# Gathers issued in parts, each part after a round of VectorE on the chunk ahead

## The chip, the cores and the metric

The kernel runs on one core of a Trainium2 chip. The metric is the device time of one execution in microseconds (us), the median of several runs. The engines are named as in the profile: PE (TensorE), DVE (VectorE), ACT (ScalarE), POOL (GpSimd) and SP (SyncE, which here only issues plain transfers).

## The reference

Four graph layers follow each other on 12,500 nodes of 16 features and 400,000 edges; after each comes a residual sum and a layer norm. The second layer makes two passes over the edges, so there are five passes. Each pass reads the source node's row for every edge, computes a message and sums the messages by destination:

```python
# layer 0: the edge's own 16x16 matrix, from its attributes
h = jax.nn.relu(edge_attr @ W1 + b1)
weights = (h @ W2 + b2).reshape(-1, IN_CH, OUT_CH)
messages = jnp.einsum('ei,eio->eo', node_attr[edge_index[0]], weights)
# layer 1, twice: a weighted row
msg = xw[r] * norm[:, None]
# layer 2: a matrix per relation (230 of them), then an exponential map
msg_tan = jnp.einsum('ei,eio->eo', h_tan[src], rel_weight[etype])
# layer 3: a matrix per relation (90 of them), times an attention term
msg = jnp.einsum('ei,eio->eo', h_src, W_rel[rel_type]) * e
# every pass ends so
out = jax.ops.segment_sum(messages, edge_index[1], num_segments=n_nodes)
```

## The kernel before

The edges are sorted by destination. They are cut into 125 chunks of 25 tiles; a tile is 128 edges, one on each partition. A pass `l` (0 to 4) walks over the 125 chunks in order, with five slots `s` for what a chunk needs (`S = 5`), as 25 turns of a loop with five chunks written out.

The source rows of a chunk come by two ways. `PK[l]` of its 25 tiles (0, 11, 11, 4, 5 in passes 0 to 4) are picked by PE with one-hot products from a table kept on the chip. The other 25, 14, 14, 21, 20 tiles are fetched by POOL, one indirect transfer ("gather") of 128 rows a tile, from a table in device memory into the slot's buffer `deep` (line 602). All gathers of a slot count on one semaphore, `gathered[s]`.

What orders the work around them:

- SP loads a chunk's edge words (`idx` and others) once the chunk five before it is done. Ahead of a chunk's gathers POOL waits for these words (`loaded[s]`) and for nothing else, so it may run up to five chunks ahead of DVE.
- DVE works a chunk off in rounds. In passes 0, 3 and 4 a round is a product at line 1246 (in `matrices`), which reads PE's result in PSUM and adds 1 to `mats_free` at its end; there are 8, 8 and 9 rounds a chunk. In passes 1 and 2 it is a product at line 1405 (in `gcn_pass`), which adds 1 to `picks_free`; there are 4. The reductions at lines 1231 and 1396 follow the products.
- DVE waits once a chunk for all gathers of the chunk (`columns_in`): in pass 0 ahead of round 0, in pass 3 after round 0, in pass 4 after round 1, in passes 1 and 2 after the last round, ahead of line 1414. In passes 1 to 4 the rounds before that wait (the picks) read no gathered row.
- After its rounds a chunk is scanned along the edges (line 1186). SP then stores its running sums, loads the words of a later chunk and, in passes 1 to 4, the broadcast rows of codes from which ACT makes PE's one-hots: `pick_codes` in passes 1 and 2, and `edge_types` (line 474) beside `pick_codes` in passes 3 and 4.
- After a pass POOL waits for all stores, gathers 100 columns of end sums (line 611), DVE makes the next table, and the next pass begins.

Of the kernel before, what the change touches and what calls it, by code (L numbers as in the profile page):

```python
# [50 lines left out]
def build_gnn(nc, x, src, dst, attr, type230, type90, weight, w0a, b0a, w0b, b0b, root0,  # L51
# [10 lines left out]
    CH = 25  # L62
    NCH = TILES // CH
    S = 5
# [16 lines left out]
    PK = [0, 11, 11, 4, 5]  # L81
# [8 lines left out]
    NGR = len(GRP)  # L90
# [3 lines left out]
    PICKED = [1, 2, 3, 4]  # L94
    RPK = max(PK[3:])
    assert max(n * PW[l] * JR for l in (3, 4) for _, n in RGRP[l]) <= 1600
    LOADS = [3, 2, 2, 1, 2]
    NAT = (CH + 7) // 8
    GROUPS = [[(slice(k, CH, 8), len(range(k, CH, 8))) for k in range(8)], None, None] + [
        [(slice(CH - PK[l] + t, CH - PK[l] + t + n), n) for t, n in RGRP[l]] + [(slice(t, t + n), n) for t, n in QUADS] for l in (3, 4)]  # L100
    BANKS = [[(2 * (k % 2), 2) for k in range(8)], None, None, [(4, 4)] + [(4 * (i % 2), 4) for i in range(6)] + [(3, 1)],
             [(0, 3), (3, 2), (5, 2), (0, 2), (2, 2), (4, 2), (6, 2), (3, 2), (7, 1)]]
    MATS = [0, 3, 4]
# [8 lines left out]
    def mat_base(l):  # L112

        return sum(NCH * len(GROUPS[k]) for k in MATS if k < l)

    MFREE = 16
# [24 lines left out]
    def ld_base(l):  # L141

        return 16 * IT * sum(LOADS[:l])

    with ExitStack() as ctx:
# [3 lines left out]
        def sem(name):  # L149
            return ctx.enter_context(nc.semaphore(name))  # L150
# [136 lines left out]
        pool_chunks = sem("pool_chunks")  # L287
# [3 lines left out]
        mats, mats_free = sem("mats"), sem("mats_free")  # L291
# [7 lines left out]
        picks, picks_free = sem("picks"), sem("picks_free")  # L299
# [16 lines left out]
        def gatv(s, l):  # L316
            return (gat if l else gat0)[:, s, 0:CH * GA[l]].rearrange("p (t c) -> p t c", c=GA[l])
# [42 lines left out]
        def _(sp):  # L360
# [68 lines left out]
            def load(l, it, s):  # L429
                k0 = it * (S * CH) + CH * s  # L430
                sp.wait_ge(chunks_done, it * S + (NCH * l + s + 1))
                sp.sem_inc(sp_steps, 1)
                edge_words = [(idx, src, W_SRC)]
                if l <= 2:
                    edge_words.append((wgt, weight, W_WGT))
                with sp.If(resort):
                    of = rect[:, bass.ds(k0, CH), :]
                    for to, _, k in edge_words:
                        o = of[:, :, k:k + 1]
                        sp.dma_start(to[:, s, :].unsqueeze(2), o if to is wgt else o.bitcast(I32),  # L440
                                     allow_slow_non_contiguous=True).then_inc(loaded[s], 16)
                    if l == 0:
                        sp.dma_start(att[:, s, :].rearrange("p (t c) -> p t c", c=C), of[:, :, 0:C]).then_inc(loaded[s], 16)
                with sp.Else():
                    for to, a, _ in edge_words:
                        sp.dma_start(to[:, s, :], e_view(a, k0)).then_inc(loaded[s], 16)
                    if l == 0:
                        sp.dma_start(att[:, s, :].rearrange("p (t c) -> p t c", c=C),
                                     attr.rearrange("(p t) c -> p t c", p=P)[:, bass.ds(k0, CH), :]).then_inc(loaded[s], 16)
                if l == 4:  # L450
                    sp.dma_start(term[:, s, :], e_view(term_dram, k0)).then_inc(loaded[s], 16)
# [96 lines left out]
        @block.gpsimd  # L548
        def _(pool):
            pool.memset(ident[:, :], 0.0)  # L550
            pool.memset(tri[:, :], 1.0)
            pool.iota(iota_f[:, :], [[1, P]], base=0, channel_multiplier=0, allow_small_or_imprecise_dtypes=True)
            pool.iota(negrel[:, :], [[-RH, 2]], base=0, channel_multiplier=-1, allow_small_or_imprecise_dtypes=True)
            pool.iota(negbank[:, :], [[-P, BK]], base=0, channel_multiplier=-1, allow_small_or_imprecise_dtypes=True)
            pool.drain()
            pool.affine_select(ident[:, :], ident[:, :], [[-1, P]], ALU.not_equal, 1.0, base=0, channel_multiplier=1)

            pool.affine_select(tri[:, :], tri[:, :], [[1, P]], ALU.is_gt, 0.0, base=0, channel_multiplier=-1)
            pool.drain()
            pool.memset(termw[:, :], 1.0)  # L560
            pool.drain()
            pool.affine_select(termw[:, :], termw[:, :], [[-C, 8]], ALU.is_ge, 0.0, base=0, channel_multiplier=1)
            pool.drain()
            pool.affine_select(termw[:, :], termw[:, :], [[C, 8]], ALU.is_ge, 0.0, base=C - 1, channel_multiplier=-1)
            pool.drain()
            pool.tensor_copy(identb[:, :], ident[:, :])
            pool.tensor_copy(identh[:, :], ident[:, :]).then_inc(ev["pool_consts"], 1)
            pool.wait_ge(ev["order_known"], 1)
            resort = pool.value_load(unsorted[0:1, 0:1])
            with pool.If(resort):  # L570
                pool.sem_inc(tile_free, 1)
                for sweep in range(2):
                    with pool.Fori(0, TILES) as t:
                        pool.wait_ge(cur_set, 16 + 32 * sweep)
                        pool.wait_ge(dst_in[sweep], t * 16 + 16)
                        pool.sem_inc(sort_tiles, 1)
                        pool.indirect_dma_start(cur[:, :], None, cursor_dram[:, :],
                                                bass.IndirectOffsetOnAxis(ap=recd[:, :], axis=0)).then_inc(cur_in[sweep], 16)
                        pool.wait_ge(places, t + (TILES * sweep + 1))
                        pool.sem_inc(sort_tiles, 1)  # L580
                        pool.indirect_dma_start(cursor_dram[:, :], bass.IndirectOffsetOnAxis(ap=curi[:, :], axis=0),
                                                curn[:, :], None).then_inc(cur_out[sweep], 16)
                        if sweep:
                            for piece in rec_in:
                                pool.wait_ge(piece, t * 16 + 16)
                                pool.sem_inc(sort_tiles, 1)
                            pool.indirect_dma_start(sorted_dram[:, :], bass.IndirectOffsetOnAxis(ap=posi[:, :], axis=0),
                                                    rec[:, :], None).then_inc(rec_out, 16)
                            pool.wait_ge(rec_out, t * 16 + 16)
                        pool.wait_ge(cur_out[sweep], t * 16 + 16)  # L590
                        pool.sem_inc(tile_free, 1)
            with pool.Else():
                pool.sem_inc(sort_tiles, 1)
            for l in range(5):
                pool.wait_ge(tab_st, 16 * (l + 1))
                with pool.Fori(0, IT) as it:
                    for s in range(S):
                        pool.wait_ge(loaded[s], it * (16 * LOADS[l]) + (ld_base(l) + 16 * LOADS[l]))
                        pool.sem_inc(pool_chunks, 1)
                        g = gatv(s, l)  # L600
                        for j in range(CH - PK[l]):
                            pool.indirect_dma_start(g[:, j, 0:GW[l]], None, tab_dram[l][:, :],  # L602
                                                    bass.IndirectOffsetOnAxis(ap=idx[:, s, j:j + 1], axis=0)
                                                    ).then_inc(gathered[s], 16)

                for s in range(S):
                    pool.wait_ge(stored[s], 16 * (IT * (l + 1) + 1))
                pool.wait_ge(ev["end_ready"], 1)
                v = big1[:, 0:NJ * CW[l]].rearrange("p (r c) -> p r c", c=CW[l])
                for j in range(NJ):  # L610
                    pool.indirect_dma_start(v[:, j, :], None, seg_dram[l][:, :],  # L611
                                            bass.IndirectOffsetOnAxis(ap=endi[:, j:j + 1], axis=0)
                                            ).then_inc(node_rows, 16)
# [1023 lines left out]
```

## Time and profile before

| what | us |
|---|---|
| median of 3 runs (lowest, highest) | 16085.35 (16083.6, 16087.62) |
| the profiled execution, its own time | 16084.28 |
| span of its trace, first to last instruction | 16082.3 |
| busy in it: PE, DVE, ACT, POOL | 12357.6, 12669.7, 7996.7, 11918.2 |

The span is the sum of five passes and of the short stages between them, since a pass needs the whole table of the one before. What a pass takes is the time of one chunk, times 125. Starts in the rows below are us from the span's start.

### The profile page before, as it was taken

Reading aid. Unit: us, or ns where it says so; the run is one execution under the profiler, and the core shown is the slowest. Engines: PE = TensorE matmul, PEld = TensorE weight load, DVE = VectorE, ACT = ScalarE, POOL = GpSimd, SP = SyncE. Lnnn points to the kernel's source line nnn. Section 1 sums busy time; section 2 is a strip of 40 time slices with the busy share of each in tenths; the row PEclk is TensorE's granted clock in tenths of the full one; section 3 lists DMA queues with packets and bytes.
Section 4 is the critical chain, followed back from the end, with each engine's and each line's share of the span. In section 5 each row is a group of like instructions: output and inputs, shape, how many; then the busy total and the mean of one; then the engine's idle time right before and its main releaser. Section 6 shows DMA issues by size and latency. Waiting matters only on the chain.

```text
span 16082.3 us, 197728 instructions
## 1 busy us (share of the span) xinstructions
PE 12357.6 (77%) x62964; PEld 11162.3 (69%) x62964; DVE 12669.7 (79%) x13271; ACT 7996.7 (50%) x6941; POOL 11918.2 (74%) x12266
## 2 busy tenths in 40 slices
PE   5777777777599999599999488888888377777774
PEld 4555555555599999599999477777777367666664
DVE  6777777777577777477777599999999599999996
ACT  1111111111366666366666377777777255555552
POOL 6777777777677777677777677777777577777776
PEclk8888888888799999799999788989889677777776
DMA  1111111111122221122222122222222122222221
GB/s 34 27 28 28 28 27 28 28 28 26 31 40 39 40 39 39 26 40 39 40 39 39 34 50 50 51 50 50 50 50 48 40 63 63 60 63 63 60 63 38
DMA packets 810943, 675.53 MB, mean 42 GB/s; under 512 B 420919, under 2 KB 729495, under 8 KB 810245
## 3 DMA queue, kind: packets, MB, share of 16 engines
q1 hardware_dynamic: 418882, 545.90, 11.4%
q0 software_dynamic: 392000, 128.94, 9.3%
q8 instruction: 23, 0.38, 0.0%
q14 instruction: 38, 0.31, 0.0%
HBM read 507.78 MB, written 166.09 MB: 42 GB/s over the span
## 4 chain that ended last, share of the span: by engine, by line
POOL 56%; issue 19%; DVE 9%; DVEq 9%; PE 5%; DMA 0%; SPq 0%; ACT 0%; POOLq 0%; ACTq 0%
POOL deep L602 53%; DVE big L1246 6%; PE PS L819 4%; DVEq L1004 4%; DVEq L1251 4%; POOL deep L611 3%; DVEq L1189 0%; DVE acc L1186 0%; DVE acc L1520 0%; DVE sml L1515 0%; DVEq L1240 0%; SPq L374 0%; DVE sml L1507 0%; DVE big L1530 0%; DVE sml L1531 0%
## 5 line engine op out<-in xcount | busy, mean ns | idle before, releaser
L602 POOL DMA_INDIRECT deep<-table,idx x11750 | 11436.1, 973 | 3861.4 <-issue 3579.1
L761 PE MATMUL PS<-tparts,hot 125*128 125x400 f32 x22000 | 4160.9, 351 | 486.4 <-DVE big L1405 310.2
L761 PEld LDWEIGHTS PS<-tparts,hot 125*128 125x128 f32 x22000 | 4076.0, 192 | 571.0 <-DVE big L1405 391.9
L1246 DVE TENSOR_TENSOR big<-PS,deep 128x768 f32<-128x768 f32 (+4 forms) x2750 | 2984.4, 1085 | 1105.3 <-DMA deep<-table,idx 511.6
L819 PE MATMUL PS<-tparts,rhot 125*128 125x426 f32 (+1 forms) x9000 | 2270.8, 424 | 528.9 <-DVE big L1246 293.4
L819 PEld LDWEIGHTS PS<-tparts,rhot 125*128 125x128 f32 x9000 | 2149.8, 243 | 614.1 <-DVE big L1246 320.4
L908 ACT ACTIVATE hot<-deep,ones_col 128x1536 fp32r<-128x1536 bf16 x1000 | 1444.6, 1469 | 1469.6 <-PE PS L761 1429.6
L718 PE MATMUL PS<-w0b_sb,big 128*128 128x256 f32 x6250 | 1807.1, 434 | 477.1 <-DVE big L1246 439.2
L718 PEld LDWEIGHTS PS<-w0b_sb,big 128*128 128x128 f32 x6250 | 1336.6, 221 | 971.8 <-DVE big L1246 521.1
L833 PE MATMUL PS<-wx,hot 115*128 115x272 f32 x12500 | 1728.4, 293 | 323.4 <-DVE big L1246 323.4
L1231 DVE TENSOR_REDUCE acc<-big 128x64 f32<-128x1024 f32 (+2 forms) x1875 | 1939.7, 1035 | 18.4
L833 PEld LDWEIGHTS PS<-wx,hot 115*128 115x128 f32 x12500 | 1615.6, 188 | 431.6 <-DVE big L1246 414.3
L1405 DVE TENSOR_TENSOR big<-PS,sel 128x1200 f32<-128x1200 f32 x1000 | 1303.8, 1304 | 729.4 <-PE PS L761 642.7
L833 PE MATMUL PS<-w,hot 90*128 90x256 f32 x6250 | 1241.5, 361 | 779.8 <-DVE big L1246 779.1
L868 ACT ACTIVATE big<-PS,b0a_sb 128x512 f32<-128x512 f32 x1000 | 580.8, 595 | 2510.6 <-PE PS L701 2510.6
L833 PEld LDWEIGHTS PS<-w,hot 90*128 90x128 f32 x6250 | 1090.5, 256 | 918.3 <-DVE big L1246 915.4
L969 ACT ACTIVATE hot<-deep,ones_col 128x3072 fp32r<-128x3072 bf16 (+1 forms) x500 | 1143.7, 2288 | 654.0 <-PE PS L833 654.0
L902 ACT ACTIVATE deep<-wide,negbank 128x1408 bf16<-128x1408 f16 x1000 | 1387.8, 1458 | 78.8 <-DMA wide<-pick_codes 42.4
L1396 DVE TENSOR_REDUCE deep<-big 128x48 f32<-128x1200 f32 x1000 | 1291.9, 1292 | 18.3
L954 ACT ACTIVATE deep<-wide,negrel 128x3200 bf16<-128x3200 bf16 x375 | 1093.6, 2948 | 0.0
L944 ACT COPY msg<-acc 128x425 f32<-128x425 f32 (+1 forms) x250 | 357.5, 1430 | 1405.1 <-DVE acc L1186 1405.1
L1231 DVE TENSOR_REDUCE msg<-big 128x64 f32<-128x1088 f32 x875 | 1011.4, 1156 | 9.2
(279 smaller groups left out, 9688.9 us busy)
## 6 DMA issues: line engine op xcount, KB each, us to landing
wide<-edge_types SPq DMA_DIRECT2D x250, 800.0 KB, 6.0
deep<-table,idx POOLq DMA_INDIRECT x11750
wide<-pick_codes SPq DMA_DIRECT2D x250, 352.0 KB, 3.5
running<-msg SPq DMA_DIRECT2D x250, 212.5 KB, 2.0
running<-msg SPq DMA_DIRECT2D x250, 200.0 KB, 2.0
running<-msg SPq DMA_DIRECT2D x125, 400.0 KB, 2.5
wide<-in_edge_attr SPq DMA_DIRECT2D x125, 200.0 KB
tabo<-pick_codes SPq DMA_DIRECT2D x125, 160.0 KB, 4.5
```

Of the source, the lines that this page charges most:

```text
L602: pool.indirect_dma_start(g[:, j, 0:GW[l]], None, tab_dram[l][:, :], bass.IndirectOffsetOnAxis(ap=idx[:, s, j:j + 1], axis=0)).then_inc(ga ...
L718: last = pe.matmul(PS[:, b, (u % 2) * CC:(u % 2) * CC + CC], hsb[:, k % 2, u * P:u * P + P], w0b_sb[:, :], start=True, stop=True)
L761: last = pe.matmul(o, poneh[0:NQ, m, c], tparts[0:NQ, k, m * JC:m * JC + JC], start=m == 0 and k == 0, stop=m == BK - 1 and k == 1)
L819: last = pe.matmul(o, rhot[0:NQ, m, c], tparts[0:NQ, k, m * pc:m * pc + pc], start=m == 0 and k == 0, stop=m == BK - 1 and k == 1)
L833: last = pe.matmul(o, oneh[0:K, h, (t0 + u) * P:(t0 + u) * P + P], rhs, start=z == 0, stop=z == len(parts) - 1)
L902: last = act.activation(pdist[:, m, :], code[:, 0:NPK * P], ACT.Abs, bias=negbank[:, m:m + 1])
L908: act.activation(poneh[:, :, c], pdist[:, :, c], ACT.Relu, bias=ones_col[:, 0:1], scale=-1.0).then_inc(poneh_ready, 1)
L969: act.activation(oneh[:, 0:halves, c], dist[:, 0:halves, c], ACT.Relu, bias=ones_col[:, 0:1], scale=-1.0).then_inc(oneh_ready, 1)
L1231: dve.tensor_reduce(to, products(j), AXX, ALU.add)
L1246: dve.tensor_tensor(products(j), matv(l, j, n), xs, ALU.mult).then_inc(mats_free, 1)
L1396: return dve.tensor_reduce(gatv(s, l)[:, CH - n + t0:CH - n + t0 + w, :], chosen[:, i % 2, 0:w], AXX, ALU.add)
L1405: dve.tensor_tensor(chosen[:, i % 2, 0:w], PS[:, b:b + w, 0:JC].rearrange("p t (c r) -> p t c r", r=JR), sel[:, t0:t0 + w].unsqueeze(2).to ...
```

## The change

A chunk's gathers are cut into as many parts as the pass has rounds, as even as the numbers allow: 4, 3, 3, 3, 3, 3, 3, 3 in pass 0; 4, 4, 3, 3 in passes 1 and 2; 3, 3, 3, 3, 3, 2, 2, 2 in pass 3; 3, 3, 2, 2, 2, 2, 2, 2, 2 in pass 4. Ahead of part `r` POOL waits until DVE's round `r` of the chunk just ahead has ended (the count on `mats_free` or `picks_free`), and adds 1 to `pool_chunks`, which nobody waits for. The first chunk of a pass meets these counts at once.

```diff
+            STARTS = []
+            for l in range(5):
+                n, rounds = CH - PK[l], len(GROUPS[l]) if l in MATS else NGR
+                STARTS.append([sum(n // rounds + (k < n % rounds) for k in range(r)) for r in range(rounds)])
+
+            def round_done(l, it, s, r):
+
+                if l in MATS:
+                    ng = len(GROUPS[l])
+                    pool.wait_ge(mats_free, it * (S * ng) + (MFREE + mat_base(l) + ng * (s - 1) + r + 1))
+                else:
+                    pool.wait_ge(picks_free, it * (S * NGR) + (NGR + NGR * (PICKED.index(l) * NCH + s - 1) + r + 1))
+                pool.sem_inc(pool_chunks, 1)
+
             for l in range(5):
                 pool.wait_ge(tab_st, 16 * (l + 1))
                 with pool.Fori(0, IT) as it:
...
                         for j in range(CH - PK[l]):
+                            if j in STARTS[l]:
+                                round_done(l, it, s, STARTS[l].index(j))
                             pool.indirect_dma_start(g[:, j, 0:GW[l]], None, tab_dram[l][:, :],
```

On POOL at the beginning of pass 0, before (`loaded0` is the count of slot 0's words; `DMA` is a gather, `x24` are 24 of them):

```order
L596 UNCONDITIONAL_BRANCH [waits tab_st]
L596 ISA
L602 DMA deep<-table,idx 128x32 [waits loaded0]
L602 DMA deep<-table,idx 128x32 x24
L602 DMA deep<-table,idx 128x32 [waits loaded1]
L602 DMA deep<-table,idx 128x32 x24
```

The same place in the changed program, whose lines stand 16 further down from there on:

```order
L610 UNCONDITIONAL_BRANCH [waits tab_st]
L610 ISA
L603 ISA [waits loaded0]
L618 DMA deep<-table,idx 128x32 [waits mats_free]
L618 DMA deep<-table,idx 128x32 x3
L603 REGISTER_ALU
L618 DMA deep<-table,idx 128x32 [waits mats_free]
L618 DMA deep<-table,idx 128x32 x2
```

No gather has moved past another; a register operation and a wait for a count of DVE now stand ahead of every part.

On POOL at the beginning of pass 3, before:

```order
L596 UNCONDITIONAL_BRANCH [waits tab_st]
L596 ISA
L602 DMA deep<-table,idx 128x16 [waits loaded0]
L602 DMA deep<-table,idx 128x16 x20
L602 DMA deep<-table,idx 128x16 [waits loaded1]
```

And in the changed program:

```order
L610 UNCONDITIONAL_BRANCH [waits tab_st]
L610 ISA
L603 ISA [waits loaded0]
L618 DMA deep<-table,idx 128x16 [waits mats_free]
L618 DMA deep<-table,idx 128x16 x2
L603 REGISTER_ALU
L618 DMA deep<-table,idx 128x16 [waits mats_free]
L618 DMA deep<-table,idx 128x16 x2
```

Here the first part has three gathers, and its wait is for round 0, the picks' product. The rows of the other engines are the same but for their line numbers.

## Rows read from the trace of the kernel before

**Rows 1.** The page: chain that ended last, by engine; queues behind it are marked q.
```profile
POOL 56%; issue 19%; DVE 9%; DVEq 9%; PE 5%; DMA 0%; SPq 0%; ACT 0%; POOLq 0%; ACTq 0%
```

**Rows 2.** Gathers by pass (0, 3, 4): count, busy, mean ns, idle by cause.
```profile
L602 POOL DMA_INDIRECT deep<-table,idx x3125 | 2983.2, 955 | 1034.2 <-issue 951.8 <-DMA wide<-in_edge_attr 82.1 <-DMA running<-msg 0.3
L602 POOL DMA_INDIRECT deep<-table,idx x2625 | 2577.6, 982 | 848.7 <-issue 799.6 <-DMA idx<-in_src 49.1
L602 POOL DMA_INDIRECT deep<-table,idx x2500 | 2445.7, 978 | 832.1 <-issue 761.6 <-DMA term<-edge_term 70.5
```

**Rows 3.** Timeline, pass 0, first and last chunk: start, us, instruction, [idle before].
```profile
85.97 1.11 POOL L602 DMA_INDIRECT deep<-table,idx  x1 [82.06 <-DMA wide<-in_edge_attr]
116.09 0.94 POOL L602 DMA_INDIRECT deep<-table,idx  x1 [0.30 <-issue]
...
119.01 1.23 DVE L1246 TENSOR_TENSOR big<-PS,deep 128x1024 f32<-128x1024 f32 x1 [33.75 <-DMA deep<-table,idx]
133.83 0.96 DVE L1246 TENSOR_TENSOR big<-PS,deep 128x768 f32<-128x768 f32 x1 [0.16 <-issue]
...
4020.35 0.94 POOL L602 DMA_INDIRECT deep<-table,idx  x1 [0.30 <-DMA running<-msg]
4022.79 1.23 DVE L1246 TENSOR_TENSOR big<-PS,deep 128x1024 f32<-128x1024 f32 x1 [4.52 <-DMA deep<-table,idx]
```

**Rows 4.** Timeline after pass 0: POOL's start after a count from DVE.
```profile
4053.91 0.21 DVE L1314 CAST endi<-na 125x100 int32<-125x100 f32 x1
4055.02 0.94 POOL L611 DMA_INDIRECT deep<-running,endi  x1 [33.73 <-DVE endi L1314]
```

**Rows 5.** Timeline of pass 1: chunks 0 and 1, then chunks 43 and 44.
```profile
4233.70 1.41 DVE L1405 TENSOR_TENSOR big<-PS,sel 128x1200 f32<-128x1200 f32 x1 [16.67 <-PE PS L761]
4234.70 0.95 POOL L602 DMA_INDIRECT deep<-table,idx  x1 [0.30 <-issue]
...
5002.85 0.99 DVE L1405 TENSOR_TENSOR big<-PS,sel 128x800 f32<-128x800 f32 x1 [0.19 <-PE PS L761]
5006.59 0.94 POOL L602 DMA_INDIRECT deep<-table,idx  x1 [0.30 <-issue]
```

**Rows 6.** Pass 3: gathers before 10508.45 (53 chunks), then the timeline.
```profile
L602 POOL DMA_INDIRECT deep<-table,idx x1113 | 1094.2, 983 | 387.9 <-issue 338.9 <-DMA idx<-in_src 49.1
10508.49 0.94 POOL L602 DMA_INDIRECT deep<-table,idx  x1 [0.30 <-issue]
10513.59 0.33 SPq L474 DMA_DIRECT2D wide<-edge_types  x1
10513.96 1.82 DVE L1246 TENSOR_TENSOR big<-PS,sel 128x1600 f32<-128x1600 f32 x1 [0.84 <-PE PS L819]
10517.61 1.28 DVE L1246 TENSOR_TENSOR big<-PS,deep 128x1088 f32<-128x1088 f32 x1
```

**Rows 7.** Transfers issued: KB each, median us from issue to landing.
```profile
wide<-edge_types SPq DMA_DIRECT2D x250, 800.0 KB, 6.0
```

**Rows 8.** Pass 4: gathers before 13996.6 (51 chunks), waits, timeline.
```profile
L602 POOL DMA_INDIRECT deep<-table,idx x1020 | 996.2, 977 | 381.0 <-issue 310.6 <-DMA term<-edge_term 70.5
DVE big L1246 <- DMA deep<-table,idx: 33.3, 16, 2.8
13995.57 0.94 POOL L602 DMA_INDIRECT deep<-table,idx  x1 [0.30 <-issue]
13996.61 0.33 SPq L474 DMA_DIRECT2D wide<-edge_types  x1
14001.06 1.22 DVE L1246 TENSOR_TENSOR big<-PS,deep 128x1024 f32<-128x1024 f32 x1 [2.42 <-DMA deep<-table,idx]
14021.42 1.49 DVE L1246 TENSOR_TENSOR big<-PS,sel 128x1275 f32<-128x1275 f32 x1 [0.28 <-issue]
14021.81 0.94 POOL L602 DMA_INDIRECT deep<-table,idx  x1 [0.31 <-issue]
```

**Rows 9.** Stretch at the picks' products of pass 3: engines' busy us, PEclk, DMA share, GB/s.
```profile
10505.00:10508.00 3.00, 2.96 (x9) 2.96 (x10) 2.77 (x5) 0.86 (x1) 2.39 (x3) 0.50 0.08 6
```

## The prediction

> **What bounds the kernel now.** I read the chain of work that ended last first. POOL holds 56% of the span in it and "issue" 19% [rows 1]; "issue" is the 0.30 us that stands ahead of every gather. So for most of the span the chain runs from gather to gather on POOL. The groups of instructions, taken pass by pass, say it for a chunk [rows 2]: busy time and "issue" together, by the count, are (2983.2 + 951.8) / 3125 = 1.259 us a gather in pass 0, so 25 of them take 31.48 us a chunk; (2577.6 + 799.6) / 125 = 27.02 us in pass 3; (2445.7 + 761.6) / 125 = 25.66 us in pass 4. In none of these rows has POOL an idle time that a chunk would account for: it waits at the head of a pass, and then never. POOL therefore sets the pace in passes 0, 1, 2 and 4. In pass 3 DVE and PE go at the same pace as POOL, while POOL is ahead of them: the timeline [rows 6] shows its first gather of chunk 53 at 10508.49, 7.3 us before round 0 of chunk 52 ends (10513.96 + 1.82 = 10515.78).
>
> The question is then in which passes a wait for the chunk ahead stops an engine that never stood still.
>
> **What the change adds.** No gather is added, removed or reordered. There are (8 + 4 + 4 + 8 + 9) x 125 = 4125 waits, each with a count on a semaphore and a register operation.
>
> A wait that is met at once: the nearest row is a chunk's first gather, which has a wait for `loaded` ahead of it. It starts 0.30 us after the gather before it, as the others do [rows 5, 6]. So I take nothing for it; the far end is a tenth of a us, 413 us for all.
>
> A wait that stops POOL costs a restart as well. POOL's only start after a count of DVE [rows 4]: DVE ends at 4053.91 + 0.21 = 4054.12, POOL's transfer begins at 4055.02, 0.90 us later. The low end is the 0.30 us between running gathers. I take 0.90, since it is the same kind of wait on the same queue.
>
> *Pass 0.* Here round 0 itself reads gathered rows, so a loop closes: round 0 of a chunk, then all 25 gathers of the next, then their landing, then round 0 of the next. Round 0 takes 1.23 us; the restart 0.90; 25 gathers without the first gap 31.48 - 0.30 = 31.18; the landing, from the end of the last gather to round 0, is 119.01 - 117.03 = 1.98 us in the first chunk (the 25th gather after 85.97 is that at 116.09) and 4022.79 - 4021.29 = 1.50 in the last [rows 3]; I take 1.75. The sum is 35.06 us, 3.58 more than 31.48, and 124 chunks have one ahead: **+444 us**. The later parts add nothing: the tightest is part 4, whose round ends 133.83 + 0.96 - 119.01 = 15.8 us after round 0 began [rows 3], while POOL can come to it only after 1.23 + 0.90 + 13 x 1.259 = 18.5. Behind POOL's wait only later gathers are queued, and DVE waits for them; PE and ACT then wait for DVE with time to spare. Ends: a restart of 0.30 gives 3.58 - 0.60 = 2.98, +370; a landing of 1.98 gives +472.
>
> Here a rule speaks against the change. The Trainium skill (DMA: Bandwidth & Descriptors, Rules for kernel authors) says to issue a DMA early and wait late, so that the fixed cost overlaps; its section on the SWDGE path puts that cost at about 2.0 us. The trace agrees in kind, with 1.50 to 1.98 us; by 2.0 pass 0 would pay 31 us more, an estimate from that page.
>
> *Passes 1 and 2.* The rounds are picks and need no gathered row, and the wait for gathers comes after the last. In the middle of pass 1 round 3 of chunk 43 ends at 5002.85 + 0.99 = 5003.84, before POOL begins chunk 44 at 5006.59 [rows 5]: every part finds its count met. Only the first chunks differ, where DVE starts late: chunk 1's first gather was at 4234.70, and round 0 of chunk 0 ends at 4233.70 + 1.41 = 4235.11; with the restart that is 1.3 us lost. With the next chunk I take 3 us for each pass, **+6 us**.
>
> *Pass 3.* Round 0 is a pick and the wait for gathers stands after it. POOL, now 7.3 us ahead of round 0, must start 0.90 us behind it. Its 21 gathers then end 0.90 + 27.02 - 0.30 = 27.62 us after round 0 of the chunk ahead, and DVE's round 1 needs them landed. Round 1 starts 10517.61 - 10515.78 = 1.83 us after round 0 ends. So from round 1 of a chunk it takes 27.02 - 1.83 = 25.19 us to the end of the next round 0, and from there 27.62 + L to round 1 of the chunk after that: two chunks take 52.8 + L. With a quiet landing of L = 1.75 that is 27.28 a chunk, +32 us. But the landing is not quiet: SP issues the 800 KB load of `edge_types` at 10513.59, 2.2 us before round 0 ends, and it lands 6.0 us after its issue [rows 6, 7]. Pass 4 shows what that does to a gather: the last of chunk 50 ends at 13996.51, the load is issued at 13996.61, and DVE can start only at 14001.06, L = 4.55, 4.45 after the load's issue [rows 8]. In pass 3 a period T puts the last gather 27.62 + 2.2 - T after the load's issue, 1.6 us for T = 28.2. Its landing then lies between 4.45 us and the load's own 6.0 after that issue; the middle, 5.2, gives L = 3.6 and T = (52.8 + 3.6) / 2 = 28.2, which agrees. That is 1.18 us x 124, **+146 us**; with L = 4.55 it would be +205.
>
> *Pass 4.* Two pick rounds stand ahead of the wait for gathers, so the landing mostly fits. But 16 times in the pass DVE waits for gathers that were caught behind the load [rows 8], and after such a delay POOL is ahead: in chunk 51 round 0 ends at 14021.42 + 1.49 = 14022.91, POOL's first gather of chunk 52 was at 14021.81 and must now be at 23.81, 2.0 us later. POOL sets the pace, so 16 x 2.0 = **+32 us**; bounds 0 (DVE is the slower at those chunks) and 100 (the later gathers meet the load three times as often).
>
> The sum is 444 + 6 + 146 + 32 = 628 us on the profiled execution's 16084.28, whose span and edges lie within 2 us of it. The median is 1 us above that execution: 16085 + 628 = **16,713 us**.
>
> **The rivals.**
> *Pass 3 lands quietly*: the load's issue hangs on DVE's scan and may move out of the way. 444 + 6 + 32 + 32 gives 16,600. Against it: scan, load and round 0 move together.
> *The restart costs 0.30*: 74 us less in pass 0, half of 0.6 x 124, 37, in pass 3, 10 in pass 4: 16,592. Against it stands the row at 0.90, for it only that a single such start is shown.
> *Gathers escape a conflict with DVE.* A gather takes 0.94 us [rows 3], but 0.955 to 0.982 on average [rows 2]: 8006.5 us for 8250 of them, 250 more than at 0.94, and some 360 for all 11,750 at that rate, as if some meet DVE's work. If half were spared, 16,713 - 180 = 16,533. The skill (GPSIMD Engine Reference, Key points) names contention with DVE instructions of two SBUF inputs; no row here shows which. Against it: POOL now rests after a chunk's last gather, when DVE only multiplies from PSUM.
> *Every part's wait costs a tenth of a us, met or not*: +413, 17,125. Against it the gaps of 0.30.
> *TensorE's clock in pass 3*: the picks' matmuls begin at a granted clock of 0.50 [rows 9], the lower level. More idle time ahead of them may stretch that: one us more a chunk, halved in the two-chunk loop, is +62, about 16,780.
> *Not slower*: the waits are met everywhere as in passes 1 and 2, and the time stays at 16,085. It decides at the point where round 0 ends before POOL is through with the same chunk's gathers. In pass 0 round 0 needs those very gathers, so it cannot; only if the counts admitted POOL a chunk earlier than I read them could it be.
>
> **How the numbers follow.** Forecast 0.65 (own range 16,620 to 16,810), quiet landing 0.10, cheap restart 0.06, conflict 0.04, clock 0.05, paid waits 0.05, not slower 0.03, others 0.02. The range reaches down to the conflict's 16,533 (16,530) and up to 16,880, where pass 3's L of 4.55, pass 4's 100 and pass 0's 472 meet (+155). Outside lie paid waits and not slower. About 0.2% (32 us) is what a measurement here can tell from no change: slower by more 0.96, within 0.02, faster 0.02, the last two from "not slower" and what is left.
>
> **What the profile after would show.** Pass 0: one POOL wait on DVE of about 4 us a chunk, none at later parts; a chunk of 35.1 us; DVE's wait for gathers grown by 3.6. Passes 1 and 2 as long as now. Pass 3: 28.2 us a chunk, DVE waiting for gathers at round 1 of nearly each, which it never did. Pass 4: up to 16 more waits on POOL. The forecast is wrong if gaps within a chunk exceed 0.30, if POOL starts much sooner than 0.9 us after a round, or if pass 3 keeps 27 us.

## The result and the profile after

The changed kernel takes 16827.3 us (median of 8 runs, 16818.32 to 16837.17) against 16093.49 us for the kernel before (8 runs, 16083.6 to 16100.39): a ratio of 1.0458, 95% interval 1.0446 to 1.0469. It is slower by 734 us, where 628 were forecast; the forecast was 16,713 us. The time lies inside the whole range, 16,530 to 16,880, but 17 us above the forecast's own, 16,620 to 16,810.

The page of the changed kernel first: the chain by engine, which answers to [rows 1], and the groups of the gathers (line 602 before, 618 now) and of DVE's products (1246 before, 1262 now); the columns are busy us, mean ns of one, and the idle time ahead of them with what ended it.

```profile
DVE 26%; POOL 22%; PE 16%; issue 14%; DVEq 13%; DMA 9%; SPq 0%; POOLq 0%; ACT 0%; ACTq 0%
...
L618 POOL DMA_INDIRECT deep<-table,idx x11750 | 11418.1, 972 | 4633.8 <-issue 3303.5
...
L1262 DVE TENSOR_TENSOR big<-PS,deep 128x768 f32<-128x768 f32 (+4 forms) x2750 | 2985.8, 1086 | 1869.3 <-DMA deep<-table,idx 1111.0
```

The chain no longer runs along POOL; it goes round POOL, DMA, DVE and its sequencer, and PE. A page can look like this when a loop has closed, though one of the experiments below has the same look without the cost. Where it closed is seen pass by pass. The gathers of passes 0, 3 and 4, which answer to [rows 2]:

```profile
L618 POOL DMA_INDIRECT deep<-table,idx x3125 | 2988.7, 956 | 1451.9 <-issue 948.5 <-DVE big L1262 503.4
L618 POOL DMA_INDIRECT deep<-table,idx x2625 | 2547.8, 971 | 1168.2 <-issue 707.6 <-DVE big L1262 411.4 <-DMA idx<-in_src 49.2
L618 POOL DMA_INDIRECT deep<-table,idx x2500 | 2455.6, 982 | 860.4 <-issue 699.4 <-DVE big L1262 90.4 <-DMA term<-edge_term 70.7
```

Busy and idle time of a row add up to the pass on POOL, so the cost of the change can be read off against [rows 2]:

| pass | before, us | after, us | more | forecast |
|---|---|---|---|---|
| 0 | 4017.4 | 4440.6 | +423 | +444 |
| 3 | 3426.3 | 3716.0 | +290 | +146 |
| 4 | 3277.8 | 3316.0 | +38 | +32 |

In passes 1 and 2 a chunk went from 17.990 and 17.978 us to 17.995 and 17.994: +3 us for the two. All together come to 754 us, and the span grew by 16831.0 - 16082.3 = 748.7; these two profiled executions lie 15 us further apart than the medians.

*Pass 0*, the seam between two chunks in the timeline (start, us, instruction, idle time before it), which answers to [rows 3, 4]:

```profile
2208.95 0.95 POOL L618 DMA_INDIRECT deep<-table,idx  x1 [0.30 <-issue]
2213.59 0.94 POOL L618 DMA_INDIRECT deep<-table,idx  x1 [3.69 <-DVE big L1262]
...
2211.59 1.23 DVE L1262 TENSOR_TENSOR big<-PS,deep 128x1024 f32<-128x1024 f32 x1 [5.43 <-DMA deep<-table,idx]
```

The last gather ends at 2209.90, round 0 starts 1.69 us later and ends at 2212.82, and POOL starts 0.77 us behind that. The gap of 3.69 us is there once a chunk, and no gap inside a chunk of this pass is over 0.36 (the largest four stand where part 4 begins). The averages are 1.63 us of landing, 0.80 of restart and a period of 34.89 us (averages here and below are over a pass's chunks, the first six left out; periods are from the first gathers of its first and last chunk, by 124).

*Pass 3*, a seam in its middle, which answers to [rows 6]:

```profile
11295.24 0.94 POOL L618 DMA_INDIRECT deep<-table,idx  x1 [0.30 <-issue]
11296.48 0.95 POOL L618 DMA_INDIRECT deep<-table,idx  x1 [0.30 <-issue]
11298.94 0.94 POOL L618 DMA_INDIRECT deep<-table,idx  x1 [1.51 <-DVE big L1262]
11300.19 0.94 POOL L618 DMA_INDIRECT deep<-table,idx  x1 [0.30 <-issue]
11301.44 0.94 POOL L618 DMA_INDIRECT deep<-table,idx  x1 [0.30 <-issue]
11304.30 0.94 POOL L618 DMA_INDIRECT deep<-table,idx  x1 [1.92 <-DVE big L1262]
...
11296.33 1.82 DVE L1262 TENSOR_TENSOR big<-PS,sel 128x1600 f32<-128x1600 f32 x1 [0.48 <-PE PS L835]
11302.23 1.29 DVE L1262 TENSOR_TENSOR big<-PS,deep 128x1088 f32<-128x1088 f32 x1 [2.16 <-DMA deep<-table,idx]
...
11296.02 0.33 SPq L474 DMA_DIRECT2D wide<-edge_types  x1
```

The last gather of a chunk ends at 11297.43, 1.41 us after SP issued the 800 KB load. Round 1 can start only at 11302.23: a landing of 4.80 us, 6.21 after the load's issue; the page gives the load itself 6.1 us. POOL began the next chunk at 11298.94, 0.79 us after round 0, and sent part 0 (three gathers). Then it stopped a second time, for part 1: round 1 ends at 11303.52, and the fourth gather starts 0.78 us later, after a gap of 1.92 us where 0.30 is normal. What DVE and POOL waited for in this pass (us in total, times, longest):

```profile
DVE big L1262 <- DMA deep<-table,idx: 216.8, 107, 3.8
DVE big L1262 <- PE PS L849: 101.2, 113, 1.4
...
POOL deep L618 <- DVE big L1262: 411.4, 315, 13.7
```

Before, DVE never waited for a gather here. POOL's 315 waits are 2.5 a chunk, and a single one at the first part would make 125. In the timeline POOL stops at the first gather of 112 chunks and at the fourth, where part 1 begins, of 101; no other part stops, and nearly all the rest are gaps of 0.30 that the profile now ascribes to DVE. The stops inside a chunk cost, over all chunks, 1.23 us a chunk beyond the normal gaps.

*Pass 4*: DVE's waits for gathers, which answer to the waits in [rows 8]:

```profile
DVE big L1262 <- DMA deep<-table,idx: 70.9, 25, 3.3
```

They are 25 in place of 16; POOL starts 1.24 us after round 0 on average, and was 0.45 behind it before. It stops at the first gather of 48 chunks, for 0.6 us each beyond the 0.30: 29 us. That is also what the idle time of the row grew by (860.4 against 832.1); the other 10 of the 38 us are busy time of the gathers. The run below whose pass 4 has no waits (only pass 0 keeps them) has this busy time too, so these 10 need not be the change's:

```profile
L618 POOL DMA_INDIRECT deep<-table,idx x2500 | 2454.9, 982 | 832.3 <-issue 832.3
```

### The profile page after: what moved, and what is told of

It reads as the page before. It is cut to its first block, busy times and chain, and to the rows that moved or that the text cites. A ratio compares the mean times of both kernels' runs of the same rounds, so it can differ in the third digit from the quotient of the medians.

```text
span 16831.0 us, 205978 instructions
## 1 busy us (share of the span) xinstructions
PE 12553.7 (75%) x62964; PEld 11339.4 (67%) x62964; DVE 12683.8 (75%) x13271; ACT 7997.5 (48%) x6941; POOL 11900.3 (71%) x12266
## 4 chain that ended last, share of the span: by engine, by line
DVE 26%; POOL 22%; PE 16%; issue 14%; DVEq 13%; DMA 9%; SPq 0%; POOLq 0%; ACT 0%; ACTq 0%
POOL deep L618 19%; DVE big L1262 11%; DMA deep<-table,idx 8%; DVEq L1267 8%; PE PS L777 7%; PE PS L734 5%; DVE big L1421 3%; POOL deep L627 3%; DVE wide L1313 2%; DVEq L1020 2%; DVE acc L1202 2%; DVE Y L1314 2%; PE PS L717 1%; PE PS L849 1%; DVE acc L1430 1%
## 5 line engine op out<-in xcount | busy, mean ns | idle before, releaser
L835 PE MATMUL PS<-tparts,rhot 125*128 125x426 f32 (+1 forms) x9000 | 2196.9, 414 | 533.3 <-DVE big L1262 298.2
L734 PE MATMUL PS<-w0b_sb,big 128*128 128x256 f32 x6250 | 1891.3, 449 | 819.8 <-DVE big L1262 781.9
L835 PEld LDWEIGHTS PS<-tparts,rhot 125*128 125x128 f32 x9000 | 2077.0, 235 | 617.5 <-DVE big L1262 325.2
L734 PEld LDWEIGHTS PS<-w0b_sb,big 128*128 128x128 f32 x6250 | 1394.0, 231 | 1341.1 <-DVE big L1262 864.1
L849 PE MATMUL PS<-wx,hot 115*128 115x272 f32 x12500 | 1890.7, 312 | 511.4 <-DVE big L1262 511.0
L849 PEld LDWEIGHTS PS<-wx,hot 115*128 115x128 f32 x12500 | 1790.6, 209 | 606.9 <-DVE big L1262 600.5
```

The lines of the kernel that those rows point to most:

```text
L734: last = pe.matmul(PS[:, b, (u % 2) * CC:(u % 2) * CC + CC], hsb[:, k % 2, u * P:u * P + P], w0b_sb[:, :], start=True, stop=True)
L835: last = pe.matmul(o, rhot[0:NQ, m, c], tparts[0:NQ, k, m * pc:m * pc + pc], start=m == 0 and k == 0, stop=m == BK - 1 and k == 1)
L849: last = pe.matmul(o, oneh[0:K, h, (t0 + u) * P:(t0 + u) * P + P], rhs, start=z == 0, stop=z == len(parts) - 1)
```

## The experiments

Theory, once the two traces were compared: the cost is a loop through the first part in passes 0 and 3 and, in pass 3, a landing behind the 800 KB load that makes a later part, part 1, stop again. Met waits are free. Rivals: every wait is paid for; the restart and the parts cost pass 3 its time, without the load; the passes disturb one another.

**One pass alone keeps its waits.** Three kernels, each from the changed one:

```diff
-                            if j in STARTS[l]:
+                            if l == 0 and j in STARTS[l]:
```

> Of the changed kernel only pass 0 keeps the parts and their waits; passes 1 to 4 issue their gathers as before. Theory (the cost is a closed loop through round 0 in pass 0 and a longer landing with renewed stalls in pass 3; a wait that is already met costs nothing): pass 0 has a period of 34.9 us a chunk where it was 31.5, so 124 x 3.4 = +423 us on 16,093: about 16,516 us. Rival (each of the 8 waits of a chunk is paid by itself, about 0.1 us): pass 0 would not be told apart here, but its period would be made of many gaps of 0.1 us inside a chunk and not of one gap ahead of its first gather.

Measured: 16492.07 us on 16079.75, ratio 1.0255 (1.0238 to 1.0272), +412 us. The pass is 2990.7 + 1443.9 = 4434.6 us long; its period is 34.84 us, and there is no gap over 0.36 inside a chunk.

```diff
+                            if l == 3 and j in STARTS[l]:
```

> Only pass 3 keeps the parts and their waits. Theory: the loop of pass 3 (round 1's start to the next round 0's end, restart, 27.7 us of gathers with their renewed stalls, 4.4 us of landing, over two chunks) gives about 29.3 us a chunk by itself, where it was 27.0: 124 x 2.3 = +289 us, about 16,382 us. Rival (the loss of pass 3 is carried over from what pass 0 leaves late, or a wait costs by itself wherever it stands): +146 us or less, about 16,240 us.

Measured: 16348.59 us on 16079.75, ratio 1.0165 (1.0148 to 1.0182), +269 us. The gathers of pass 3 in it:

```profile
L618 POOL DMA_INDIRECT deep<-table,idx x2625 | 2543.9, 969 | 1162.7 <-issue 715.7 <-DVE big L1262 397.7 <-DMA idx<-in_src 49.3
```

That is 3706.6 us, +280 on [rows 2], with a landing of 4.36 us and 1.21 us of stops inside a chunk. So pass 3 loses its time by itself, all but 10 of the 290 us, and does not carry it over from pass 0.

```diff
+                            if l in (1, 2, 4) and j in STARTS[l]:
```

> Only passes 1, 2 and 4 keep the parts and their waits. Theory: +2 us from passes 1 and 2 and +38 us from pass 4, where the first part is late for round 0 of the chunk ahead: about 16,120 us on the 16,080 us of the kernel before in the same hours; with the runs that keep pass 0 alone (+412) and pass 3 alone (+269) that gives +721 us, against the +734 us of the whole change. Rival (there is a cost that only the parts of all passes together have): this run near +40 us, the sum some tens of us short of the whole; or, with a paid price for each wait, +200 us here.

Measured: 16136.17 us on 16091.3, ratio 1.0030 (1.0018 to 1.0041), +45 us. The three runs sum to 412 + 269 + 45 = 726 us, against 734 for the whole change: the passes' costs add up, and the 8 us left for a cost that they share are less than the intervals (18 to 27 us to either side of each figure) can tell.

**All waits, but for the chunk two ahead** (passes 0, 3 and 4):

```diff
-                    pool.wait_ge(mats_free, ... + ng * (s - 1) + r + 1))
+                    pool.wait_ge(mats_free, ... + ng * (s - 2) + r + 1))
```

> All parts and all waits of passes 0, 3 and 4 stay, but a part waits for its round of the chunk two ahead, which is long done; passes 1 and 2 are those of the changed kernel. Theory (met waits are free): the time of the kernel before, 16,093 us, to at most 40 us above it. Rival (every wait costs GpSimd's queue about a tenth of a microsecond, met or not): 25 waits a chunk in these passes, 125 chunks, +310 us, about 16,400 us.

Measured: 16086.95 us on 16079.75, ratio 1.0004 (0.9994 to 1.0013). The page's chain, and the gathers of passes 0 and 3:

```profile
DVE 26%; POOL 26%; DVEq 18%; PE 14%; issue 12%; DMA 4%; POOLq 0%; SPq 0%; ACT 0%; ACTq 0%
```

```profile
L618 POOL DMA_INDIRECT deep<-table,idx x3125 | 2989.2, 957 | 1032.6 <-issue 1011.6 <-DVE big L1262 20.7 <-DMA running<-msg 0.3
L618 POOL DMA_INDIRECT deep<-table,idx x2625 | 2575.6, 981 | 848.8 <-issue 760.6 <-DMA idx<-in_src 49.1 <-DVE big L1262 39.0
```

All 4125 waits are there, and together they cost at most the interval's upper end, 0.0013 x 16080 = 21 us, which is 5 ns each. The idle time is that of [rows 2]; only the label of some gaps has changed from "issue" to DVE. The chain is a warning: by its shares this kernel looks like the changed one, not like [rows 1], and its time is that of the kernel before. The waits behind these labels were not close ones: where a part of pass 0 or 3 begins with such a gap, the round that it waits for had ended 13 us or more before. The profile infers who ended a gap from the times at which the awaited count moved, and a later round can move it inside a gap. So waits that were met long before can give the chain another way back without costing anything.

**Only the first part waits**, in every pass:

```diff
-                            if j in STARTS[l]:
-                                round_done(l, it, s, STARTS[l].index(j))
+                            if j == 0:
+                                round_done(l, it, s, STARTS[l].index(j))
```

> Only the first part of a chunk waits (for round 0 of the chunk just ahead), in every pass; the other parts go out behind it with no wait. Theory: pass 0 stays as in the changed kernel (+423 us), since its later waits are met; pass 3 loses the 1.2 us a chunk of stalls between its gathers, and its two-chunk loop falls to (25.6 + 0.83 + 26.7 + 4.0)/2 = 28.5 us, +185 us; pass 4 +38 us; in all about 16,740 us. Rivals: the later parts cost nothing in pass 3, so the time stays at 16,827 us; or all the later waits cost a tenth of a microsecond each, 28 a chunk, and the time falls by some 350 us to about 16,480 us.

Measured: 16731.36 us on 16079.75, ratio 1.0404 (1.0387 to 1.0422), +652 us. The gathers of pass 3:

```profile
L618 POOL DMA_INDIRECT deep<-table,idx x2625 | 2575.6, 981 | 1067.7 <-issue 774.5 <-DVE big L1262 244.1 <-DMA idx<-in_src 49.1
```

That is 3643.3 us, 73 less than in the changed kernel and 217 more than before. So of pass 3's 290 us the first part alone makes 217, and the later parts 73. The loop closes in numbers: (25.48 from round 1 to the end of the next round 0, + 0.93 restart, + 26.69 of gathers, + 4.26 of landing) / 2 = 28.68, and the period is 28.77 us (28.67 without the first six chunks, which the averages leave out). Pass 0 kept its cost, 34.81 us a chunk against 34.84 with all its waits in the run of pass 0 alone: there the later waits are met.

**Pass 3 with a small load of codes**, once on the changed kernel and once on the kernel before:

```diff
-                n = NCOL * P if l <= 2 else CH * P
+                n = NCOL * P if l <= 2 else P if l == 3 else CH * P
...
-                             of[bass.ds(it * S + s, 1), :].rearrange("a n -> (a n)").partition_broadcast(P)
+                             of[bass.ds(it * S + s, 1), 0:n].rearrange("a n -> (a n)").partition_broadcast(P)
...
+            pool.memset(wide[:, TILES:3 * CH * P // 2], 0.0)
```

> The changed kernel, whose pass 3 loads of each chunk's edge_types only the first 128 of 3200 codes (32 KB in place of 800 KB on SyncE's queue), so that most relation codes of pass 3 are left out and the arithmetic runs on what lies there; a clearing of that memory at the start is added. Theory (the landing behind the 800 KB load is what feeds the loop of pass 3): the landing falls to about 1.5 us, round 1 is early again, the stalls of the later parts go, the loop is (25.6 + 0.83 + 26.7 + 1.5)/2 = 27.3 us a chunk where it was 29.35, so some 250 us less than the changed kernel: about 16,570 us. Rival (the restart and the parts themselves cost pass 3 its 289 us, the load has nothing to do with it): within 30 us of 16,827.

> The control to the run before: the kernel before with the same small load in pass 3, which leaves out most of its relation codes. Theory: GpSimd's issue sets pass 3 there (26.7 of 27.0 us a chunk), so the shorter landing gives next to nothing: 0 to 40 us below the kernel before, 16,040 to 16,080 us. Rival (the load slows the pass by itself, by its share of the DMA engines): 100 us or more below.

Measured: 16590.8 us on the changed kernel, 1.0312 (1.0294 to 1.0329) of the kernel before with its 16091.3; and 16088.9 us on the kernel before, 0.9999 (0.9989 to 1.0009). In the first, the gathers of pass 3, what DVE waited for at them, and the load:

```profile
L619 POOL DMA_INDIRECT deep<-table,idx x2625 | 2591.9, 987 | 888.7 <-issue 737.0 <-DVE big L1263 102.6 <-DMA idx<-in_src 49.2
```

```profile
DVE big L1263 <- DMA deep<-table,idx: 24.4, 49, 1.9
```

```profile
wide<-edge_types SPq DMA_DIRECT2D x125, 32.0 KB
```

Pass 3 takes 3480.6 us, 235 less than in the changed kernel and 54 more than before. The landing is 1.77 us (it was 4.37), the extra gaps inside a chunk are 0.04 us (1.23), and the loop gives (25.25 + 0.84 + 26.87 + 1.77) / 2 = 27.37 for a measured 27.46 (27.38 without the first six chunks). The control gains nothing from the small load, since POOL's issue sets its pass. So the load takes no time that could be told from the kernel before and costs the changed one 235 us: the change put its landing into a loop.

**Each part one round earlier**: part 0 waits for nothing, part `r` for round `r - 1`:

```diff
-                            if j in STARTS[l]:
-                                round_done(l, it, s, STARTS[l].index(j))
+                            if j and j in STARTS[l]:
+                                round_done(l, it, s, STARTS[l].index(j) - 1)
```

> All parts stay, but each waits one round earlier: the first part for nothing, part r for round r-1 of the chunk just ahead. Theory: the cost is the closed loop of the first part alone. In pass 0 round 0 of the chunk ahead ends about 3 us after that chunk's last gather, and four gathers of the next take 5.0 us, so part 1 finds its wait met and the period is back at 31.5 us; in pass 3 three gathers (3.8 us) pass before part 1 asks for round 0, and part 2 asks for round 1 after 7.6 us, when its start lies 4.4 us behind the last gather: met or just late, 27.0 to 27.8 us a chunk. In all 16,080 to 16,190 us. Rival (the chain through every part, not the first, holds the queue): above 16,400 us.

Measured: 16097.91 us on 16091.3, ratio 1.0003 (0.9993 to 1.0012). The gathers of passes 0 and 3:

```profile
L618 POOL DMA_INDIRECT deep<-table,idx x3125 | 2981.1, 954 | 1035.1 <-issue 900.0 <-DMA wide<-in_edge_attr 83.0 <-DVE big L1262 51.8
L618 POOL DMA_INDIRECT deep<-table,idx x2625 | 2573.7, 980 | 870.1 <-issue 755.2 <-DVE big L1262 65.8 <-DMA idx<-in_src 49.1
```

Pass 0 is back at 4016.2 us, pass 3 at 3443.8 (+18). POOL is allowed just one part of a lead, and that is enough to take the loop off the path, but for 57 stops at part 1 in pass 3, 21 us in all.

**In pass 0 the first part waits for round 3 in place of round 0**, and nothing else waits:

```diff
-                            if j in STARTS[l]:
-                                round_done(l, it, s, STARTS[l].index(j))
+                            if l == 0 and j == 0:
+                                round_done(l, it, s, 3)
```

> Only pass 0 waits, and only its first part, but for round 3 of the chunk just ahead in place of round 0. Round 3 ends 6.74 us after round 0 in the run that keeps pass 0 alone. Theory (the period is one chunk's issue plus landing plus the time to the round waited for plus the restart, in a closed loop): 34.84 + 6.74 = 41.6 us a chunk, 124 x 6.74 = 836 us above that run's 16,492: about 17,330 us. Rival (DVE catches up between the chunks, since its own work on a chunk is shorter than the period, or the gap is a fixed price of a stopped queue): well under that, 16,500 to 17,000 us.

Measured: 17272.57 us on 16101.29, ratio 1.0727 (1.0709 to 1.0745), +1171 us. A seam of pass 0, the gathers around it and rounds 0 and 3:

```profile
2574.92 0.94 POOL L618 DMA_INDIRECT deep<-table,idx  x1 [0.30 <-issue]
2585.75 0.94 POOL L618 DMA_INDIRECT deep<-table,idx  x1 [9.88 <-DVE big L1262]
...
2577.59 1.22 DVE L1262 TENSOR_TENSOR big<-PS,deep 128x1024 f32<-128x1024 f32 x1 [13.23 <-DMA deep<-table,idx]
...
2584.01 0.96 DVE L1262 TENSOR_TENSOR big<-PS,deep 128x768 f32<-128x768 f32 x1 [0.36 <-PE PS L734]
```

Round 3 ends at 2584.97, and POOL starts 0.78 us behind it. The period is 40.96 us = 31.20 of issue + 1.58 of landing + 1.22 of round 0 + 6.16 to the end of round 3 + 0.80 of restart. The 6.74 us taken for the way from round 0 to round 3 was 0.58 too much; the loop itself holds to 0.01 us. The rivals' catching up does not happen.

## Why the prediction was right, and where it was not

- **What bounds the kernel, and pass 0.** The loop was right in each of its members: 1.23 + 0.80 + 31.24 + 1.63 = 34.90 us, forecast 35.06 and measured 34.89. The restart taken from a single row at 0.90 was 0.80. The later parts are met there, as forecast: the run in which only the first part waits has nearly the same pass 0, and the gaps of up to 0.36 us stand at part 4, which the prediction called the tightest. DVE's wait for gathers grew by less than the 3.6 us a chunk that were forecast: from 470.3 to 818.6 us over the pass, some 2.8 a chunk, with some 0.7 more of waiting for PE.
- **Passes 1, 2 and 4.** +3 and +38 us, forecast +6 and +32; the run with these passes alone gives +45. That pass 4 came out so near is partly luck: 16 stops of 2.0 us were forecast, and there were 48 of 0.6. Why POOL came early at so many chunks was not tried.
- **Pass 3 is the term that was mis-sized**, by half: +146 forecast, +290 measured, beyond the +205 that was its upper end. The mechanism, a two-chunk loop through a landing lengthened by the 800 KB load, was right: the small load takes 235 of the 290 us away. Three of its members were too small. The gathers of a chunk took 27.70 us, not 26.72, because part 1 stops again for a round 1 that is itself late: (27.70 - 26.72) / 2 x 124 = 61 us, and 73 by the run without the later waits. The prediction looked at the later parts in pass 0 only and let them pass as met here, and its own sign of being wrong, gaps within a chunk over 0.30, came in 101 chunks of this pass. The landing was 4.37 us, not the 3.6 of a middle value: 48 us. A chunk's last gather ends 1.2 us after the load's issue on average, so it lands 5.6 after that issue, nearer to the load's own 6.1 than to the 4.45 of the row in pass 4. And the way from round 1 to the next round 0 was forecast at 25.19 us and grew to 25.60: 25 us. With the restart's -4 these make 130 of the 144 us that were missing. Of the other 14, some 10 lie in the first six chunks: without them the period is 29.27 us, and with them 29.35.
- **Why the way from round 1 grew** is seen on PE, behind the seam of pass 3 shown above: its start and DVE's round 3 in the timeline, and two stretches of 1 us (busy us of PE, PEld, DVE, ACT and POOL, granted clock, DMA share, GB/s).

```profile
11303.58 3.69 PE L849 MATMUL PS<-wx,hot 115*128 115x272 f32 x15 [3.09 <-DVE big L1262]
11307.42 1.29 DVE L1262 TENSOR_TENSOR big<-PS,deep 128x1088 f32<-128x1088 f32 x1 [1.17 <-PE PS L849]
11304.00:11305.00 1.00, 1.00 (x6) 1.00 (x6) 1.00 (x2) 1.00 (x2) 0.70 (x1) 0.50 0.00 0
11307.00:11308.00 1.00, 1.00 (x10) 1.00 (x10) 0.58 (x1) 1.00 (x2) 0.74 (x1) 0.98 0.11 8
```

PE begins these products 0.06 us after round 1 ends, and the late round 1 made it stand still for 3.09 us. The granted clock is then 0.50, the lower of PE's two levels, where the matmuls take 0.43 us in place of 0.29, and round 3 has to wait for them. In the kernel before, PE's pause at this place was 0.84 us in chunk 52, and the granted clock stayed at 1.00:

```profile
10518.95 3.28 PE L833 MATMUL PS<-wx,hot 115*128 115x272 f32 x24 [0.84 <-DVE big L1246]
10519.00:10520.00 1.00, 1.00 (x8) 1.00 (x9) 0.85 (x1) 0.18 (x1) 0.93 (x1) 1.00 0.19 29
```

Over the changed kernel's chunks (from the seventh to the last but one) round 3 started 3.61 us after the end of round 1 in the 102 whose round 1 found DVE idle for 0.3 us or more, and 2.84 us after it in the other 16, as in the kernel before. DVE's wait ahead of round 3 grew from 0.15 to 0.82 us a chunk, and its wait ahead of the next round 0 shrank from 0.61 to 0.33. The granted clock of the pass fell from 0.90 to 0.87. So the clock rival came true in kind, at round 3 instead of the picks, with at most the way's 25 us in place of the 62 that it named. No run held the clock still, so the 25 us are not split further.
- **The range.** That 16,827 us lie inside it is luck in part: its upper end was there for a pass 3 of +205, a pass 4 of +100 and a pass 0 of +472, and none of the three came. It took in the time because pass 3's overrun was smaller than the room left for the other two.
- **The rivals.** *Quiet landing*: not here; the small load shows what it would have been, 54 us in pass 3. *Restart of 0.30*: 0.77 to 0.79 in each seam shown, 0.80 on average in pass 0. *Paid waits*: at most 5 ns each. *Not slower*: it would need counts that admit POOL earlier, and the two runs that admit it earlier, by a chunk or by one part, lie at 1.0004 and 1.0003. *Gathers escape a conflict*: in pass 0 a gather took 956 ns after 955, so POOL's rest after the last gather spares nothing. In pass 3 it fell from 982 to 971, 30 us, with the later waits in place and not with the first alone (981); what it escaped there was not tried.

Two readings go with the Trainium skill. Round 0 of pass 0 follows the end of the last gather's row by 1.63 us on average, so that end is not the landing. The Trainium skill's page Perfetto Trace Analysis (DMA Instruction — SWDGE (GPSIMD)) says the same: the profiled end is that of writing the descriptors, not of moving the data; this trace agrees, with 1.63 us. And a gather's landing in pass 3 was 1.77 us beside a 32 KB load and 4.37 us beside one of 800 KB, though the two go out on different queues. The Trainium skill's page DMA: Bandwidth & Descriptors (SWDGE vs HWDGE vs iDMA) says that inside each DMA engine the queues of both kinds take turns; the 4.37 us fit that, and no run here shows the turns themselves.

## What to carry to other kernels

A wait that is met costs nothing that could be measured here; a wait that stops the engine which sets the pace closes a loop, so write down its members (issue, landing, round, restart) and see by how much their sum exceeds the engine's own work. A lead of one small part was enough here to hide nearly the whole loop, which turned +734 us into no measurable change. When one member of such a loop grows, go through the later waits again with the grown member in place, since a wait that was met with room to spare may now stop the engine a second time.

## What the runs showed of the hardware

- A gather's landing, from the end of its row to DVE's start, depends on what else is in flight: on average 1.5 to 1.8 us in pass 0 and with the small load, 4.3 to 4.4 in pass 3 behind the 800 KB load, which moves on another queue. The load costs nothing as long as no engine waits for that gather (0.9999 in the control).
- POOL's restart after a count from DVE is 0.77 to 0.79 us in the seams shown, where the gap between running gathers is 0.30.
- PE's granted clock fell to 0.50 behind a pause of 3.09 us and stayed at 1.00 behind one of 0.84 us; its matmuls of line 849 took 0.43 us at 0.50 and 0.29 at 1.00.
